# One-core audio tower: setup spread over engines, one maximum taken by matmuls, mixing rows moved, stores by row block

### Which function is being tuned?

```python
def _block(x, cw, cb, gw, gb, stride):            # layer 0: 1 -> 128 channels, 10 taps, stride 5
    y = lax.conv_general_dilated(x, cw, (stride,), 'VALID', dimension_numbers=('NCH', 'OIH', 'NCH'))
    y = y + cb[None, :, None]
    yg = y.reshape(B, NUM_GROUPS, C // NUM_GROUPS * T)
    mu, var = yg.mean(axis=-1, keepdims=True), yg.var(axis=-1, keepdims=True)
    yn = ((yg - mu) * lax.rsqrt(var + EPS)).reshape(B, C, T)
    return jax.nn.gelu(yn * gw[None, :, None] + gb[None, :, None])
...
h = jnp.einsum('bfc,ec->bfe', jnp.transpose(h, (0, 2, 1)), pw) + pb
h = h + attention(layernorm(h), W_qkv, W_proj, b_proj, proj_mat)
# feed-forward: h_idx < 768, d_idx < 192; 3 widths e, 3 ratios r
C0 = C0 + alpha_e[i] * alpha_r[j] * (m_out[:, None] * m_in[None, :])   # summed over i, j; m_out = h_idx < r * e
h = h + einsum(new_gelu(einsum(layernorm(h), w_fc * C0) + b_fc * c0b), w_proj * C1) + b_proj * c1b
```

### What was edited?

ScalarE now makes the high f16 part of the samples of batches 1 to 3; VectorE makes the low part of batch 1 in the setup and those of batches 2 and 3, with the copies that double them, in batch 0's slots 3, 6, 9 and 12. The four strided sums of the samples become a tree of additions. The Gram copy and its matmuls go ahead of the splitting and turning of batch 0. The maximum of the folded weights over the partitions is taken by a PE transpose, a VectorE maximum and a PE broadcast in place of GpSimd's all-reduce, and the hooks around it are moved. The mixing rows leave the hooks for row blocks 1 to 4 of batch 3 in the K loop. A batch is stored in two halves, the last half of the last batch row block by row block.

```diff
@@ -382,6 +383,10 @@
...
+        act.wait_ge(up_made, 1)
+        for b in range(1, B):
+            nc.scalar.activation(x16[:, b, :, 0], xs[:, b, :], ACT.Identity, scale=up[0:P, 6 + b:7 + b]).then_inc(rest_high, 1)
@@ -473,7 +478,7 @@
...
-        v.tensor_scalar(up[:, 6:6 + B], inv2[:, 6:6 + B], 64.0, None, ALU.mult)
+        v.tensor_scalar(up[:, 6:6 + B], inv2[:, 6:6 + B], 64.0, None, ALU.mult).then_inc(up_made, 1)
@@ -504,15 +509,33 @@
...
-        split_x(0)
-        for b in range(B):
-            v.tensor_reduce(xsum[:, b, :], buf(y[2], P, [[1, CW], [CS, NCH]], off=b * XW), AX_X, ALU.add).then_inc(x_summed, 1)
+        def split_low(b):
+            v.wait_ge(rest_high, b)
+            link(v.scalar_tensor_tensor(out=x16[:, b, :, 1], in0=xs[:, b, :], scalar=up[0:P, 6 + b:7 + b], in1=x16[:, b, :, 0],
+                                        op0=ALU.mult, op1=ALU.subtract))
+        def split_double(b):
+            v.tensor_copy(x16[:, b, :, 2:4].bitcast(I32), x16[:, b, :, 0:2].bitcast(I32)).then_inc(rest_split, 1)
         v.wait_ge(g_done, 1)
         v.tensor_copy(gram[:, :, :], p_t[0:CW, 0:B * CW].rearrange("p (b s) -> p b s", b=B)).then_inc(g_kept, 1)
+        split_x(0)
+        half_x = SP // 2
+        sums = y[3][0:P, 0:B * half_x].rearrange("p (b s) -> p b s", b=B)
+        link(v.tensor_tensor(sums, xs[:, :, 0:half_x], xs[:, :, half_x:SP], ALU.add))
+        for n in (half_x // 2, half_x // 4, half_x // 8):
+            link(v.tensor_tensor(sums[:, :, 0:n], sums[:, :, 0:n], sums[:, :, n:2 * n], ALU.add))
+        link(v.tensor_tensor(sums[:, :, 0:CS], sums[:, :, 0:CS], sums[:, :, CS:2 * CS], ALU.add))
+        link(v.tensor_tensor(xsum[:, :, 0:CS], sums[:, :, 0:CS], sums[:, :, 2 * CS:3 * CS], ALU.add))
+        link(v.tensor_tensor(xsum[:, :, CS:CW], xsum[:, :, 0:S0], xs[:, :, 0:S0], ALU.subtract))
+        v.tensor_tensor(xsum[:, :, CS:CW], xsum[:, :, CS:CW], xs[:, :, SP:XW], ALU.add).then_inc(x_summed, 1)
         split_w(1)
         split_w(2)
-        for b in range(1, B):
-            split_x(b)
+        split_low(1)
+        split_double(1)
@@ -601,6 +624,10 @@
...
+            if t.layer == 1 and t.batch == 0 and not t.final and t.j in (3, 9):
+                split_low(2 + t.j // 9)
+            if t.layer == 1 and t.batch == 0 and not t.final and t.j in (6, 12):
+                split_double(2 + t.j // 12)
@@ -649,18 +676,6 @@
...
-        pe.wait_ge(x_split, 1)
-        turn_chunks(0, 0, p_l0[:, 0, :])
-        turn_chunks(1, 0, p_l0[:, 1, :])
...
-        turn_first(1, NCH // 6)
         pe.wait_ge(g_kept, 1)
         pe.wait_ge(w_kept, 2)
...
         last.then_inc(u_done, 1)
-        pe.wait_ge(x_summed, B)
...
+        pe.wait_ge(x_split, 1)
+        turn_chunks(0, 0, p_l0[:, 0, :])
+        turn_chunks(1, 0, p_l0[:, 1, :])
...
+        turn_first(1, NCH // 6)
+        pe.wait_ge(x_summed, 1)
         pe.matmul(p_y[:, 1, 0:B * CW], ones[0:P, :], xsum[:, :, :].rearrange("p b s -> p (b s)"), start=True, stop=True).then_inc(u_done, 1)
...
         pe.wait_ge(w_kept, 7)
-        pe.wait_ge(x_split, B)
@@ -746,6 +773,7 @@
...
                 pe.wait_ge(t_kept, (t.batch + 1) * (NCH // 2) + t.j)
+                pe.wait_ge(rest_split, t.batch + 1)
                 turn_chunks(t.j, t.batch + 1, p_t)
@@ -911,7 +940,7 @@
...
-    EMBED = max(FOLD + 25, ROWS1 + 2)
+    EMBED = max(FOLD + 27, ROWS1 + 2)
@@ -982,13 +1011,25 @@
...
+        def store(b, half, r0, r1, parts, p0=0):
+            row = b * (E * (R * P - 1)) + p0 * R * E + r0 * E
+            sp.dma_start(bass.AP(out.tensor, row, [[R * E, parts], [1, (r1 - r0) * E]]),
+                         osb[p0:p0 + parts, r0:r1, :].rearrange("p r e -> p (r e)")).then_inc(stored[half], 16)
...
         for b in range(B):
-            ffn_out_done.wait(sp, b, R)
-            row = b * (E * (R * P - 1))
-            sp.dma_start(bass.AP(out.tensor, row, [[R * E, P - 1], [1, R * E]]), osb[0:P - 1, :, :].rearrange("p r e -> p (r e)")).then_inc(stored, 16)
...
-        sp.wait_ge(stored, 32 * B)
+            ffn_out_done.wait(sp, b, 3)
+            store(b, 0, 0, 3, P)
+            if b == B - 1:
+                for r in range(3, R):
+                    ffn_out_done.wait(sp, b, r + 1)
+                    store(b, 1, r, r + 1, P - r // (R - 1))
+            else:
+                ffn_out_done.wait(sp, b, R)
+                store(b, 1, 3, R, P - 1)
+                store(b, 1, 3, R - 1, 1, P - 1)
+        sp.wait_ge(stored[0], 16 * B)
+        sp.wait_ge(stored[1], 32 * (B - 1) + 48)
@@ -1047,9 +1088,6 @@
...
-        if c == FOLD + 12:
-            pool.wait_ge(folded_max, 1)
-            pool.partition_all_reduce(scales[:, 1:2], scales[:, 0:1], C, bass.bass_isa.ReduceOp.max).then_inc(folded_all, 1)
@@ -1115,20 +1153,20 @@
...
-        if c == FOLD + 14:
+        if c == FOLD + 16:
             act.wait_ge(scaled, 1)
         for n, (b0, x0, m, c0) in enumerate(FOLDED):
-            if c == FOLD + 14 + n // 2:
+            if c == FOLD + 16 + n // 2:
@@ -1293,43 +1331,42 @@
...
-        if c == FOLD + 5:
+        if c == FOLD + 4:
...
-        if c == FOLD + 10:
+        if c == FOLD + 8:
             v.wait_ge(weights_turned, 4)
...
-        if c == FOLD + 11:
+        if c == FOLD + 9:
             link(v, most_n)
             v.tensor_reduce(scales[:, 0:1], most[:, :], AX_X, ALU.max).then_inc(folded_max, 1)
-        if c == FOLD + 13:
+        if c == FOLD + 12:
+            v.wait_ge(max_turned, 1)
+            v.tensor_reduce(most[0:1, 0:1], bank[0:1, 2, 384:384 + C], AX_X, ALU.max).then_inc(max_kept, 1)
+        if c == FOLD + 15:
             v.wait_ge(folded_all, 1)
+            link(v, v.tensor_copy(scales[:, 1:2], bank[:, 2, 352:353]))
             factors(v, 0, 1, 1)
             v.tensor_scalar(rowscale[:, :], mask[:, :], up[:, 0:1], None, ALU.mult)
             v.tensor_scalar(square[:, 1:2], up[:, 0:1], -1.0, None, ALU.mult)
             v.tensor_scalar(square[:, 0:1], unscale[:, 0:1], NORM * math.sqrt(0.5), None, ALU.mult).then_inc(scaled, 1)
         for n, (b0, x0, m, c0) in enumerate(FOLDED):
-            if c == FOLD + 15 + n // 2:
+            if c == FOLD + 17 + n // 2:
...
-        if c == FOLD + 24:
+        if c == FOLD + 26:
             v.wait_ge(folded_low, 10)
             v.tensor_tensor(abq[:, :], ab[:, WA - FE:WA], sel[:, :], ALU.add).then_inc(ready, 1)
-        for i in range(3):
-            if c == FOLD + 6 + i:
-                mix_rows(v, i)
-        if c == FOLD + 9:
-            mix_sums(v)
@@ -1446,8 +1483,8 @@
...
-                    if half == 0 and r == 0 and f >= 1:
-                        v.wait_ge(stored, f * 32)
+                    if r == 0 and f >= 1:
+                        v.wait_ge(stored[half], f * 16 * (half + 1))
@@ -1522,6 +1559,10 @@
...
+                if b == B - 1 and 1 <= r <= 3:
+                    mix_rows(v, r - 1)
+                if b == B - 1 and r == 4:
+                    mix_sums(v)
@@ -1593,16 +1634,22 @@
...
-        if c == FOLD + 8:
+        if c == FOLD + 6:
             pe.wait_ge(turnw_kept, 4)
             pe.wait_ge(weights_kept, 4)
             fold_rows(weight)
-        if c == FOLD + 9:
+        if c == FOLD + 7:
             fold_features(weight)
-        if c == FOLD + 19:
+        if c == FOLD + 11:
+            pe.wait_ge(folded_max, 1)
+            pe.transpose(bank[0:1, 2, 384:384 + C], scales[:, 0:1], ident[:, :]).then_inc(max_turned, 1)
+        if c == FOLD + 14:
+            pe.wait_ge(max_kept, 1)
+            pe.matmul(bank[:, 2, 352:353], ones[0:1, :], most[0:1, 0:1], start=True, stop=True).then_inc(folded_all, 1)
+        if c == FOLD + 21:
             pe.wait_ge(folded_low, 5)
             fold_rows(column)
-        if c == FOLD + 20:
+        if c == FOLD + 22:
             fold_features(column)
         for q in range(3):
             if c == EMBED + q:
```

More of the change, by code:

```diff
@@ L261, in audio_tower @@
     x_split, x_summed = sem("x_split"), sem("x_summed")
+    up_made, rest_high, rest_split = sem("up_made"), sem("rest_high"), sem("rest_split")
     t_mm, t_kept = sem("t_mm"), sem("t_kept")
@@ L649, in turn_chunks @@
             last.then_inc(t_mm, 1)
+        pe.wait_ge(g_kept, 1)
+        pe.wait_ge(w_kept, 2)
+        for b in range(B):
+            for i in range(CH):
+                at = (b * CH + i) * CW
+                last = pe.matmul(p_y[:, 0, at:at + CW], w0T[:, i, :], gram[:, b, :], start=True, stop=True)
+        last.then_inc(u_done, 1)
         pe.wait_ge(x_split, 1)
@@ L887, in transformer @@
     small_kept, turnw_kept = sem("small_kept"), sem("turnw_kept")
+    max_turned, max_kept = sem("max_turned"), sem("max_kept")
     scaled, w0_high, forward_turned, forward_kept, turned_free = sem("scaled"), sem("w0_high"), sem("forward_turned"), sem("forward_kept"), sem("turned_free")
@@ L905, in transformer @@
     hidden_mm, hidden_kept, ffn_out_mm, ffn_out_done = T("hidden_mm", 12), T("hidden_kept", 12), T("ffn_out_mm", 6), T("ffn_out_done", 6)
```

(38 more changed lines are left out.)

### What did one profiled run look like?

How to read it: one execution, slowest core, us unless ns; L and a number is a source line. 1 busy time by engine, 2 the same in 40 slices (tenths; PEclk the granted TensorE clock), 3 DMA queues, 4 the chain that set the end, 5 groups by cost and what they waited for, 6 DMA issues and landing times.

```text
span 990.8 us, 14191 instructions
## 1 busy us (share of the span) xinstructions
PE 821.0 (83%) x5209; PEld 535.7 (54%) x5209; DVE 653.9 (66%) x1288; ACT 484.5 (49%) x772; POOL 381.6 (39%) x368
## 2 busy tenths in 40 slices
PE   5659959998889988899867655779799998999975
PEld 4535524544445444445323322659688787777853
DVE  4967748888888788887783784777674525435340
ACT  0347737777677756766452442234344333232221
POOL 1024427765667646784332432145253410000000
PEclk9559979999999999999997887899999779999997
DMA  5000000000000010000000000100000000000000
GB/s 118 0 1 1 1 1 1 1 1 1 1 1 1 2 23 1 1 1 2 0 1 12 25 1 0 31 1 2 1 1 1 1 5 1 13 12 24 2 23 24
DMA packets 8632, 8.33 MB, mean 8 GB/s; under 512 B 4950, under 2 KB 7181, under 8 KB 8565
## 3 DMA queue, kind: packets, MB, share of 16 engines
q1 hardware_dynamic: 5109, 6.51, 2.3%
q10 hardware_dynamic: 3456, 0.93, 0.6%
HBM read 5.04 MB, written 2.30 MB: 7 GB/s over the span
## 4 chain that ended last, share of the span: by engine, by line
PE 59%; DVE 19%; issue 9%; POOL 6%; ACT 5%; DMA 1%; ACTq 0%; POOLq 0%; DVEq 0%
PE p_y L736 26%; PE bank L1636 14%; PE bank L1654 6%; PE p_l L704 3%; ACT geluf L416 3%; PE bank L1742 3%; DVE ringA L568 2%; PE bank L1678 2%; DVE ringB L568 2%; POOL ringB L348 2%; POOL ringA L348 2%; DMA y<-in_L_tok_cw 1%; DVE y L509 1%; PE bank L1680 1%; DVE front L493 1%
## 5 line engine op out<-in xcount | busy, mean ns | idle before, releaser
L736 PE MATMUL p_y<-ringA,wT 128*128 128x500 f16 (+1 forms) x1095 | 254.7, 379 | 22.4 <-DVE ringA L568 22.4
L348 POOL CAST ringA<-geluf 128x1000 f16<-128x1000 f32 x117 | 151.2, 1294 | 115.6 <-ACT geluf L416 62.5
L736 PEld LDWEIGHTS p_y<-ringA,wT 128*128 128x128 f16 x1095 | 101.9, 98 | 134.8 <-DVE ringA L568 28.2
L438 ACT COPY y<-p_y 128x500 f32<-128x500 f32 (+1 forms) x204 | 110.7, 543 | 116.0 <-PE p_y L736 115.1
L736 PE MATMUL p_y<-ringB,wT 128*128 128x500 f16 (+1 forms) x621 | 141.1, 372 | 24.5 <-DVE ringB L568 22.5
L568 DVE TENSOR_TENSOR ringA<-geluf,ringA 128x1000 f16<-128x1000 f32 x117 | 148.1, 1267 | 18.8 <-POOL ringA L348 18.0
L416 ACT ACTIVATE geluf<-y,coef 128x1000 f32<-128x1000 f32 (+1 forms) x92 | 110.3, 1203 | 71.0 <-DVE ringA L568 31.2
L416 ACT ACTIVATE geluf<-p_l,coef 128x1000 f32<-128x1000 f32 x96 | 113.8, 1187 | 22.5 <-DVE ringA L568 16.6
L607 DVE BATCH_NORM_STATS2 bstA<-y 128x6 f32<-128x500 f32 (+2 forms) x124 | 80.4, 649 | 61.2 <-ACT y L438 59.4
L348 POOL CAST ringB<-geluf 128x1000 f16<-128x1000 f32 x63 | 87.6, 1390 | 67.5 <-ACT geluf L416 57.7
L736 PEld LDWEIGHTS p_y<-ringB,wT 128*128 128x128 f16 x621 | 57.6, 99 | 92.9 <-DVE ringB L568 31.8
(11 more groups left out here) (319 smaller groups left out, 1244.3 us busy)
## 6 DMA issues: line engine op xcount, KB each, us to landing
out<-fcn SPq DMA_DIRECT2D x4, 558.0 KB
y<-in_x SPq DMA_DIRECT2D x2, 844.4 KB
y<-in_L_tok_cw ACTq DMA_DIRECT2D x4, 192.0 KB, 7.7
fcn<-in_L_ffn_w_fc SPq DMA_DIRECT2D x1, 576.0 KB, 3.9
front<-in_L_ffn_w_proj SPq DMA_DIRECT2D x1, 384.0 KB, 3.5
front<-in_L_attn_W_qkv SPq DMA_DIRECT2D x1, 288.0 KB, 3.1
front<-in_L_ffn_w_proj SPq DMA_DIRECT2D x1, 192.0 KB, 5.1
y<-in_x SPq DMA_DIRECT2D x2, 90.5 KB
```

Of the source, the lines that this page charges most:

```text
L348: pool.tensor_copy(ring_rows(u, 0, 2, first_row(u)), split_ap(geluf, u)).then_inc(hi_done, 1)
L438: nc.scalar.copy(y_out(t), p_y[:, t.bank, 0:t.size]).then_inc(evac_done, 1)
L736: last = pe.matmul(o, lhs, rhs, start=(m == 0), stop=(m == len(ops) - 1))
```

### How long did it take before?

| | us |
|---|---|
| time, median of 3 (lowest to highest) | 990.58 (989.14 to 993.07) |
| the profiled execution: time / span | 992.5 / 990.8 |
| PE busy | 821.0 (83%) |
| DVE (VectorE) busy | 653.9 (66%) |
| ACT (ScalarE) busy | 484.5 (49%) |
| POOL (GpSimd) busy | 381.6 (39%) |

### What did the forecast say?

It took VectorE's chain, then PE, to bound the setup, PE batch 0's slots, VectorE's mixing rows the fold and the store the end: 990.6 - 9.5 + 1 - 3.5 + 1.5 - 5 = 975 us, 964 to 984 in 8 of 10.

### Did it help?

New time over old: 0.9686, so faster.

The changed kernel took 961.81 us (median of 4, 955.07 to 969.49) against 990.19 us (median of 4, 989.14 to 993.07): a ratio of 0.9686, 95% interval 0.963 to 0.9742. Its profiled execution has a span of 960.8 us.

The account below looks back on a forecast made before the run.

Parts of the forecast that it names:

- right in sign: Whole kernel: faster by over 0.5% with chance 0.93, within 0.5% with 0.04, slower with 0.03.
- Fold hooks: Around the fold, where the chain ran through VectorE's mixing rows: 3.5 us saved without them.
- a possible delay: In the case against the forecast, the later hooks delay the K loop by another 5 us.
- Setup: Up to the first tower matmul: VectorE done 15 us sooner, PE limits at about 51 us, 9.5 us saved.
- Batch 0's slots: PE is the limit, VectorE's 6 us moved there mostly fit its idle time: 1 us lost.
- K loop: The mixing rows moved into the K loop cost back 1.5 us.
- The last store: At the end, a last store of 96 KB instead of 558 KB should end 5 us sooner.
- The rival: VectorE's added work paid in full, K loop delayed, setup's gain lost, only the end's 5 us won: 1002 us; slower 0.03.

### Why was the forecast wrong in size and right in sign?

The main cause of the measured outcome: of the net 28.4 us (30.0 between the two profiled executions), the fold hooks at the end of the tower brought 22.0 us (154.1 to 132.1 us between the 14th and the 21st group norm's power), because GpSimd's all-reduce is gone (11.1 us, by putting it back) and the hooks around it stand at other slots (11.3 us, by moving them in the kernel before once the all-reduce was gone). The all-reduce takes 0.38 us, but GpSimd's queue holds a configuration instruction ahead of it and another ahead of the next power, and 5.7 and 6.6 us pass from these to the work. Why the new positions bring as much is not shown in full.

- **Fold hooks: the step that failed.** The forecast took 3.5 us there, as the mixing rows taken off VectorE, and nothing for the all-reduce or for the moved hooks, which it named only as a possible delay. With the all-reduce alone put back into the changed kernel 11.1 of the 22.0 us were lost again; with a spare one whose result nobody reads, 11.3. With the mixing rows alone put back, 4.9 us were lost where they stand (14th to 15th power) and 1.6 over the whole stretch, so the forecast's one term, 3.5 us, lay between these, and the error is in the terms that were missing. In the kernel before, the PE maximum alone brought 7.0 us, and the PE maximum with the new hook positions 18.4. So the two parts need each other: the maximum is worth 7.0 us at the old positions and 11.1 at the new, and the positions 11.3 us once the all-reduce is gone (18.4 less 7.0). Together with the rows' 1.6 that is 20 of the 22.0 us; two kernels with the same code for this stretch differ by 2.0. The trace held the pause all along: an "issue" gap of 6.7 us ahead of a 0.6 us power, of which the chain of waits ran through 5.2.
- **What the positions do** is seen in rows, but was not taken apart hook by hook. Between the two full kernels both things differ: in the kernel before PE idled 8.3 us ahead of the folding matmuls, and between the 15th and 17th power its granted clock was 0.81 of full speed and the stretch 52.6 us long; in the changed one PE idled 0.7 us there, the clock was 1.00 and the stretch 42.8 us. The 8 folding matmuls that follow the idle time took 5.31 us before and 2.90 us after (L1554 and L1595), nearly the ratio of the two clock levels, 1.2 and 2.4 GHz. The positions alone show in the kernel before without the all-reduce: from the 14th to the 15th power it took 42.9 us with the old ones and 36.7 with the new, from the 15th to the 17th 49.9 us at a clock of 0.90 and 43.0 at 0.96. With the new positions and the all-reduce put back the clock was also 0.90 there, but the stretch 43.2 us. So the clock is not all of it, and how much each moved hook brings stays open.
- **Setup, forecast 9.5 us won, measured 12.0.** That VectorE would be ready sooner and PE would be the next limit was right: the chain ran through PE's Gram product and the turning with ScalarE's copies. The first tower matmul started at 48.4 us, not 51: the Gram product was sized 7.0 us from its busy time at the old place, where the granted clock was 0.50 (30 to 50 us), and took 4.9 at the new place, with a clock of 0.74 (24.4 to 29.3 us). With the setup's change alone the first power came 11.4 us sooner.
- **Batch 0's slots, forecast 1 us lost, measured 2.2.** Right in kind. PE is still busy 24.0 of 25 us, VectorE 22.0 where it had 19.1. With the setup's change alone the loss was 2.7.
- **K loop, forecast 1.5 us lost to the mixing rows; the stretch behind the tower lost 7.0 (349.5 to 356.5 us from the 21st power to the last addition).** The rows are not the cause: with the rows in the K loop and the all-reduce put back this stretch took 350.5 us, with the rows back in the hooks also 350.5. Their 4 us on VectorE cost nothing there that can be read. What differs is the clock. From the K loop's second batch to its end (642.4 to 774.1 before, 940 or 941 matmuls in each kernel) the kernel before took 131.7 us at a granted clock of 1.00, the changed one 138.1 at 0.94, the one with the rows back 140.5 at 0.91, and the kernel before with the PE maximum alone, whose K loop is that of before, 140.5 at 0.91. From there to the last addition the last two took 199.1 us at 0.96, the first two 207.0 and 207.6 at 0.91. So the profiled execution of the changed kernel had the lower clock in both stretches. Another execution of the same kernel took 955.1 us at a mean clock of 0.935, where the profiled one took 962.5 at 0.927.
- **The last store, forecast 5 us won, measured 6.6.** 9.8 us from the last addition to the end for 558 KB, 3.2 us for 93 KB. The Trainium skill, DMA: Bandwidth & Descriptors, section Anatomy of one DMA, puts the fixed part of a transfer, there one issued by GpSimd, at about 2.0 us, most of it the receipt of the write. Here the last 93 KB moved in about 1.3 of the 3.2 us (958.8 to 960.1), which leaves 1.9 us for the rest, the addition's own 0.36 and the issue included. The trace agrees with the fixed part to that extent; the store is not nearly all fixed cost, and the 558 KB moved for some 7 of the 9.8 us. The store was not tried alone.
- **The rival** (1002 us, all added work paid in full and the late hooks delaying the K loop) did not come about: from the 21st power to the K loop's second batch it is 10.9 us in both kernels, so the later hooks did not delay the K loop, and it started earlier (612.0 in place of 642.4 us).

Why does the sum of the single changes not give the whole? Setup alone 0.9894, fold hooks alone 0.9834: their product is 0.9730, and the last store's 6.6 us bring 0.966, against 0.9686 measured. Within the intervals they add up. The clock moved the K loop's stretch by 9 us between kernels whose K loop is the same (131.7 and 140.5 us), and single totals vary with it.

### What carries over to other kernels?

Read an instruction of GpSimd that brings configuration instructions with it (here an all-reduce between powers and casts) with its two configuration changes, not by its own length: look for configuration instructions in its queue and for an "issue" gap ahead of it and ahead of the next special instruction, even when nobody waits for the result. When one step is moved to other engines, look at where its hand-offs stand: the same maximum brought 7.0 us with the old hooks, where PE's transpose stands one slot behind the VectorE maximum that it reads and waited 5.7 us for it, and was part of 18.4 us with the new ones, where it stands two slots behind (2.1 us waited in the changed kernel). That the distance is what helps is likely, but was not taken apart. And judge such a stage by milestones within the traces: with the all-reduce put back the totals differed by 5 us where the stage itself differed by 11.

### What did the runs show of the hardware that was not expected?

- The pause of GpSimd falls on the instruction with the configuration instruction ahead of it. Between the all-reduce at 507.2 us and the second configuration instruction at 517.8 us it ran plain casts and copies of 0.6 to 1.9 us without one; the power behind it waited until 524.4. In the setup, too, an all-reduce is followed by a configuration instruction (at 20.0 to 20.2 us); there it cost nothing, as the next power came at 47.9 us or later.
- Stretches with practically the same instructions were granted different clocks in different kernels. From the first to the second row block of the K loop's second batch the kernel before took 9.73 us at a clock of 1.00, the changed kernel 12.12 us at 0.67, with 44 and 43 records of matmuls for the same work; PE was idle for 3.4 us in the one and 2.8 us in the other (first the kernel before, then the changed one; columns: stretch, length, busy time of PE, PEld, DVE, ACT, POOL, clock, DMA share, GB/s):

```profile
659.13:668.86 9.73, 6.31 (x44) 4.89 (x43) 4.85 (x11) 3.13 (x6) 2.31 (x2) 1.00 0.00 0
```

```profile
629.68:641.80 12.12, 9.36 (x43) 6.93 (x42) 4.93 (x12) 3.25 (x6) 2.31 (x2) 0.67 0.00 0
```

What decides it was not tried.
- A high part of 965 columns by ScalarE took 2.43 us where VectorE had taken 1.31; the three of them kept ScalarE busy from 24.2 to 30.7 us. The first copy of a turned chunk (L395, on the chain) started only then, by my estimate 0.8 us after PE's matmuls for it (29.2 to 29.9 us), and the rest was hidden.
